# First attention of a four-part transformer step in blocks of half the queries and four heads

## Chip, cores and metric

The kernel runs on the eight cores of one Trainium2 chip, each core with the same program on its own share of the inputs. The metric is the device time in microseconds of the slowest core; the time before is the median of three runs. Engines are named as in the profile: PE is TensorE (PEld its weight loads), DVE VectorE, ACT ScalarE, POOL GpSimd, SP SyncE, whose queue issues all DMAs here.

## What is computed

Four residual parts follow one another on x of 2 x 1024 tokens x 128 channels: a causal attention, a mixture of experts, a second attention with decay, the mixture again. The change lies in the first:

```python
def _L0_attn_a_ref(x, Wq, bq, Wkd, bkd, Wku, bku, Wo, bo):      # H = 16 heads, D = 8
    q = (x @ Wq + bq).reshape(B, T, H, D)
    kv_latent = gelu(x @ Wkd + bkd)
    lat = kv_latent[..., :L] + kv_latent[..., L:]
    kv = lat @ Wku + bku
    k, v = kv[..., :C].reshape(B, T, H, D), kv[..., C:].reshape(B, T, H, D)
    attn = einsum('bqhd,bkhd->bhqk', q, k) / sqrt(D)
    attn = softmax(where(causal, attn, -inf))
    return einsum('bhqk,bkhd->bqhd', attn, v).reshape(B, T, C) @ Wo + bo
...
x = x + _L0_attn_a_ref(_layernorm(x), ...)
x = x + _L0_ffn_ref(_layernorm(x), ...)
x = x + _L0_attn_b_ref(_layernorm(x), ...)
x = x + _L0_ffn_ref(_layernorm(x), ...)
```

## The kernel before, in words

Each core computes the first attention for all 1024 tokens (eight tiles of 128) of its batch row. The 16 heads go in four groups of four. `attention_phase` writes out by hand, per engine, the order of all work; engines meet at semaphores, and each engine takes its own list in order.

For a group the work is of these kinds, and the words in italics are used below.

- *Score products* (kind "S", L1001): PE multiplies one query tile with up to 512 keys into one of three PSUM banks, called slots (six slots while the first group is made). VectorE takes the row maximum of each (L1172 without mask, L1178 with the causal mask) and frees the slot. A group has 40 slots of them.
- *Turn* (kind "MT", L1186, L1007, L1197): when all maxima of a group are there, VectorE reduces them, PE transposes them, VectorE scales them, and SP sends them by four DMAs (L975) into a row of `q_stack`, so that the next product subtracts the maximum by itself.
- *Transposed products* (kind "ST", L1026): keys times queries, again into three banks. ScalarE turns each into weights with one Exp (L1080) of 128x512. A *step* is four of these, one for each head; a group has nine steps, which cover the causal triangle: eight of the pieces lie on the diagonal.
- *Selection* (L1223): POOL sets the upper triangle of a diagonal piece to zero, for the four heads at once.
- *Value products* (kind "PV", L1040): PE multiplies the weights with the values and adds up in two banks, for the two halves of the queries. In PE's list they stand two steps behind the step's transposed products (`lag` = 2).
- At a group's end ScalarE copies the two banks out (L1055), PE transposes them ("ON", L1013), VectorE divides by the sums (L1201, L1204). The next group's first value product waits for that copy.
- *Own order* (`own_order`, L1099): each core owns two of the eight tiles, and 16 small POOL instructions (L1109, L1124, L1125) bring a group's result into an order in which these come first. `order_group` stands in POOL's list at step 3 of the group after; the last group's is done by VectorE (L1144, L1149).

Beside it the experts' weights are made: `raw_weights` is loaded in eleven batches of 128x1152 float32 with two buffers (SP, L967). ScalarE scales a batch in place (L1089) in one step and rounds it to half precision (L1094) in the next; POOL subtracts to get the low half (`split`, L1230), which frees the buffer for the next load.

The order on PE: all score products of group 0, its turn, twelve slots of the next group, and then the steps, between which further score products are spread by a cost table (`cost`, `AHEAD` = 12, `EARLY` = 0.6). A turn is put in only after some more of the step's items have passed:

```python
        if turn is not None and passed > turn:
            turned += 1
            order.append(("MT", turned, 0, 0))
```

Of the kernel before, what the change touches and what calls it, by code (L numbers as in the profile page):

```python
# [22 lines left out]
P = 128  # L23
# [6 lines left out]
HG = 4  # L30
# [55 lines left out]
def kernel_program(nc, ins, spread, out):  # L86
    with ExitStack() as whole:
# [41 lines left out]
        with ExitStack() as layer:  # L129
# [14 lines left out]
            with ExitStack() as scope:  # L144
                attention_phase(nc, phase("attention1", scope), CausalScores(w, q_stack, k_stack), w, v_group,
                                attn_first, bank, later=(later_loaded, len(later)),
                                aside=(ins["experts"], wh, wl, x_tok))
# [583 lines left out]
class CausalScores:  # L731

    query_tiles, scale = KT, D ** -0.5 / QS ** 2

    s_banks, ahead, early, lag = 3, 12, 0.6, 2

    def __init__(self, w, q_stack, k_stack):
        self.q_stack, self.k_stack = q_stack, k_stack

    def q(self, g, h):  # L740

        return self.q_stack[:, g, h, :]

    def k(self, g, h):

        return self.k_stack[:, g, :]

    def max_row(self, g, h):
        row = PITCH1 * h + ROWS1
        return self.q_stack[row:row + 1, g, h, :]  # L750

    def units(self):

        half = KT // 2
        units = []
        for h in range(HG):
            for i in range(half):

                n = (i + 1) * P
                ends = [(i, 0, 0), (i + half, BANK, 1)]
                for some in ([ends] if 2 * n <= BANK else [ends[:1], ends[1:]]):
                    pieces = [(h, tile, k0, k0 + n, x * n) for x, (tile, k0, _) in enumerate(some)]
                    places = [2 * tile + part for tile, _, part in some]
                    units.append((pieces, (h, places, n, ("causal", ALU.add, BANK - n))))
            for i in range(half, KT):
                units.append(([(h, i, 0, BANK, 0)], (h, [2 * i], BANK, None)))
        return units

    def banks(self):


        def seg(j, half, col):
            q0 = max(j * P, half * BANK)
            return j, j, q0, (half + 1) * BANK, col, col if q0 == j * P else None, False
        return [[seg(0, 0, 0)], [seg(0, 1, 0)], [seg(1, 1, 0)], [seg(2, 1, 0)], [seg(3, 1, 0)], [seg(4, 1, 0)],
                [seg(1, 0, 0), seg(3, 0, 384)], [seg(2, 0, 0), seg(6, 1, 256)], [seg(5, 1, 0), seg(7, 1, 384)]]
# [51 lines left out]
def attention_phase(nc, ph, scores, w, v_group, attn_tok, bank, later=None, aside=None, keys=None):  # L830
# [25 lines left out]
    attn = attn_tok  # L856
    if aside:
        experts, wh, wl, x_tok = aside
        attn = ph.sb("attn_first_order", [P, KT, NG, HG, D], F32)
        partial = ph.sb("partial", [P, 2, 3 * PAIRS_OF_TILES - 2, OWN, HG, D], F32)  # L860
        BATCH = 3
        BATCHES = (PAIRS + 1) // BATCH
        raw = ph.sb("raw_weights", [P, 2, BATCH * 3 * P], F32)

        def halves_of(b):
            part = slice(b * BATCH, (b + 1) * BATCH)
            return (h[:, part, :].rearrange("p e n -> p (e n)") for h in (wh, wl))
    JUNK = S_BANKS + ST_BANKS
    junk = ph.sb("junk", [P, JUNK, BANK], BF16)
    if keys:  # L870
        key_taken = ph.sb("k_high_of_low_rows", [P, keys.TAKEN, BANK], F16)
# [42 lines left out]
    for g in range(1, NG):  # L914

        todo += [("K", g, j, 0) for j in range(len(keys.jobs(g)) if keys else 0)]
        todo += [("S", g, u, 0) for u in range(NU)]
# [41 lines left out]
    with nc.Block() as block:  # L959
        @block.sync  # L960
        def _(sp):
            if aside:
# [6 lines left out]
                for b in range(2):  # L969
                    load(b)  # L970
# [732 lines left out]
```

## Time and profile before

| what | us |
|---|---|
| median of three runs (537.71 to 539.40) | 537.78 |
| the profiled execution's own time | 539.66 |
| its span on the slowest core (core 3; the others 531.1 to 534.7) | 537.9 |
| PE, DVE, ACT, POOL busy in the span | 438.3, 346.2, 305.5, 200.5 |

The first attention lies between 41 and 189 us of the span, that is 27% of it. A row of the timeline has the start, the length, the engine, the line, the operation, what it writes and reads, and how many instructions are merged; in brackets the idle time before it and what ended it. A length of several merged instructions is from the first start to the last end, and neighbours overlap a little, so the pace is read from one start to the next. A row of the stretches has the length, busy time and count of each engine, and PEclk, the granted clock of TensorE (1.00 is 2.4 GHz, 0.50 is 1.2 GHz).

### The profile page before, as it was taken

The numbers are of one execution on the slowest core, as the hardware profiler recorded it, in microseconds if no ns is written. First come the engines' busy times: TensorE is split into PE (matmuls) and PEld (weight loads), VectorE is DVE, ScalarE is ACT, GpSimd is POOL, SyncE is SP. The second block draws the span as 40 slices with busy tenths as digits, with TensorE's granted clock in tenths as the row PEclk, the third lists the DMA queues.
The fourth block names the chain that finished last, engine by engine and source line by source line (L and its number), as shares of the span: only waits on it lengthen the run. The fifth ranks groups of instructions, "written<-read, shape, count | busy, mean of one in ns | idle before, by whom it ended". The sixth has DMA issues, their size and how long they took to land. (4 is left out here: it accounts for less than half of the span.)

```text
span 537.9 us, 7978 instructions; the slowest of 8 cores (531.1 to 537.9 us)
## 1 busy us (share of the span) xinstructions
PE 438.3 (81%) x2615; PEld 209.3 (39%) x2615; DVE 346.2 (64%) x945; ACT 305.5 (57%) x562; POOL 200.5 (37%) x235
## 2 busy tenths in 40 slices
PE   0777699999888566999999999967466898865996
PEld 0322123334222253344444444423232544433885
DVE  3699999999600247597665656645787888116664
ACT  2480059989898434455455544535624865854564
POOL 3501004586764210355555555543400110210554
PEclk9987589999999967799999999996965999995898
DMA  4432002313200005300000000000010000000000
GB/s 118 130 78 89 1 1 67 108 49 104 76 0 1 0 2 155 87 1 1 0 1 1 2 0 1 0 1 1 1 39 0 1 2 1 1 2 0 2 1 12
DMA packets 9465, 15.32 MB, mean 28 GB/s; under 512 B 2096, under 2 KB 6576, under 8 KB 9104
## 3 DMA queue, kind: packets, MB, share of 16 engines
q1 hardware_dynamic: 9424, 14.81, 9.8%
q8 instruction: 21, 0.34, 0.3%
q14 instruction: 20, 0.16, 0.1%
HBM read 13.06 MB, written 0.13 MB: 25 GB/s over the span
## 5 line engine op out<-in xcount | busy, mean ns | idle before, releaser
L1080 ACT ACTIVATE prob_attention<-ps 128x512 f32<-128x512 f32 (+1 forms) x224 | 115.0, 592 | 56.4 <-PE ps L1026 55.9
L1580 POOL TENSOR_TENSOR hl_moe<-hidden_moe,hh_moe 128x512 f16<-128x512 f32 (+1 forms) x99 | 98.8, 998 | 100.5 <-ACT hh_moe L1426 99.4
L1426 ACT ACTIVATE hh_moe<-hidden_moe 128x512 f16<-128x512 f32 (+1 forms) x99 | 55.4, 559 | 83.7 <-DVE hidden_moe L1546 81.7
L1546 DVE TENSOR_TENSOR hidden_moe<-ps,gated_moe 128x512 f32<-128x512 f32 (+1 forms) x96 | 57.9, 603 | 62.1 <-DVE gated_moe L1538 48.5
L1001 PE MATMUL ps<-k_stack,q_stack 128*128 128x512 f16 (+3 forms) x304 | 83.9, 356 | 14.8 <-DVE k_stack L1194 3.6
L1026 PE MATMUL ps<-q_stack,k_stack 128*128 128x256 f16 (+3 forms) x352 | 73.0, 301 | 4.0 <-ACT prob_attention L1080 3.2
L1223 POOL TENSOR_SCALAR_AFFINE_SELECT prob_attention<-prob_attention 128x512 f32<-128x512 f32 x48 | 29.5, 635 | 121.9 <-ACT prob_attention L1080 121.9
L1255 PE MATMUL ps<-xl,wh 128*128 128x512 f16 (+1 forms) x198 | 71.0, 358 | 1.7 <-PEq L225 1.7
L1256 PE MATMUL ps<-xh,wl 128*128 128x512 f16 (+1 forms) x198 | 70.7, 357 | 0.0
L1257 PE MATMUL ps<-xh,wh 128*128 128x512 f16 (+1 forms) x198 | 70.6, 357 | 0.0
L1172 DVE TENSOR_REDUCE half_max_attention<-ps 128x1 f32<-128x512 f32 x96 | 62.5, 685 | 1.2 <-PE ps L1001 0.7
L1040 PE MATMUL ps<-prob_attention,v_group 128*32 128x256 f32 (+3 forms) x704 | 57.9, 435 | 5.7 <-ACT o_sum_attention L1055 4.3
L1538 DVE SCALAR_TENSOR_TENSOR gated_moe<-ps,act_g_moe 128x512 f32<-128x512 f32 (+1 forms) x96 | 57.0, 594 | 0.6 <-PE ps L1257 0.2
L1178 DVE CUSTOM_DVE_ANT_0 junk_attention<-ps,w_causal 128x128 bf16<-128x128 f32 (+3 forms) x128 | 54.7, 485 | 4.0 <-PE ps L1001 3.1
L1444 ACT ACTIVATE act_g_moe<-ps 128x512 f32<-128x512 f32 (+1 forms) x99 | 50.5, 510 | 4.6 <-PE ps L1257 4.6
L1001 PEld LDWEIGHTS ps<-k_stack,q_stack 128*128 128x128 f16 x304 | 26.6, 103 | 65.5 <-DVE half_max_attention L1178 25.6
L1026 PEld LDWEIGHTS ps<-q_stack,k_stack 128*128 128x128 f16 x352 | 30.3, 99 | 39.8 <-ACT prob_attention L1080 29.0
L1201 DVE RECIPROCAL inverse_attention<-ps 128x16 f32<-128x16 f32 (+1 forms) x12 | 2.8, 236 | 59.0 <-PE ps L1013 59.0
L1255 PE MATMUL ps<-hl_moe,wh 128*128 128x512 f16 (+1 forms) x99 | 34.6, 350 | 2.8 <-POOL hl_moe L1580 2.8
L1381 PE MATMUL ps<-comb_moe,w_pick 128*128 128x512 f16 (+1 forms) x96 | 33.9, 353 | 1.2 <-ACT comb_moe L1430 1.2
L1256 PE MATMUL ps<-hh_moe,wl 128*128 128x512 f16 (+1 forms) x99 | 34.6, 349 | 0.0
L1257 PE MATMUL ps<-hh_moe,wh 128*128 128x512 f16 (+1 forms) x99 | 34.6, 349 | 0.0
(150 smaller groups left out, 553.9 us busy)
## 6 DMA issues: line engine op xcount, KB each, us to landing
raw_weights_attention<-in_experts SPq DMA_DIRECT2D x11, 576.0 KB, 3.7
w_pick<-in_pick SPq DMA_DIRECT2D x1, 1024.0 KB, 14.6
q_stack<-q_flat SPq DMA_DIRECT2D x16, 64.0 KB, 2.0
w_k_decay<-in_k_decay SPq DMA_DIRECT2D x1, 960.0 KB, 10.9
w_b_wu<-in_b_wu SPq DMA_DIRECT2D x1, 864.0 KB, 7.4
x_first<-in_x SPq DMA_DIRECT2D x2, 256.0 KB, 4.0
x_tok<-in_x_own_order SPq DMA_DIRECT2D x1, 512.0 KB, 16.1
w_b_wq<-in_b_wq SPq DMA_DIRECT2D x1, 512.0 KB, 4.7
```

Of the source, the lines that this page charges most:

```text
L1001: last = nc.tensor.matmul(at[:, col:col + k1 - k0], scores.q(g, h)[:, i * P:(i + 1) * P], scores.k(g, h)[:, k0:k1], start=True, stop=True)
L1026: last = nc.tensor.matmul(dst[:, col:col + q1 - q0], scores.k(g, b)[:, j * P:(j + 1) * P], scores.q(g, b)[:, q0:q1], start=True, stop=True)
L1040: last = nc.tensor.matmul(bank(O_BANK + half)[32 * h:32 * h + 32, q0 - half * BANK:q1 - half * BANK], v_group[:, jv, g, h, :], prob[:, (g ...
L1080: nc.scalar.activation(prob[:, n % PROBS, h, 0:width], bank(S_BANKS + t % ST_BANKS)[:, 0:width], ACT.Exp, scale=scores.scale).then_inc(exp ...
L1172: last = nc.vector.tensor_reduce(maxima[:, places[0]:places[0] + 1], at[:, 0:width].rearrange("p (i w) -> p i w", w=width), AX.X, ALU.max)
L1255: nc.tensor.matmul(dst, high_w, low, start=first, stop=False)
L1256: nc.tensor.matmul(dst, low_w, high, start=False, stop=False)
L1257: return nc.tensor.matmul(dst, high_w, high, start=False, stop=last)
L1426: nc.scalar.activation(hh[:, u % RING, :], hidden[:, u % RING, :], ACT.Copy).then_inc(high_done, 1)
L1538: nc.vector.scalar_tensor_tensor(out=gated[:, u % RING, :], in0=bank(UP + u % 2)[:, 0:width], scalar=1.0 / (XS * WS), in1=act_g[:, u % RIN ...
L1546: nc.vector.tensor_tensor(hidden[:, u % RING, :], turn_bank("P", u)[:, 0:width], gated[:, u % RING, :], ALU.mult)\
L1580: nc.gpsimd.tensor_tensor(hl[:, u % RING, :], hidden[:, u % RING, :], hh[:, u % RING, :], ALU.subtract)\
```

## The change

A new function `causal_attention` takes the place of `attention_phase` for the first attention; `attention_phase` stays for the second. The kinds of work are the same, as are all products, Exps, maxima and selections. What is new:

1. The work goes in eight *blocks* of half the queries and one group: blocks 0 to 3 are the first 512 queries of the four groups (ten slots of score products, three steps of 4, 4 and 2 Exps), blocks 4 to 7 the second 512 (26 slots, seven steps, of 26 Exps). There are eight turns in place of four, each of 16 rows, and 32 DMAs of maxima in place of 16.
2. The two PSUM banks of the value products are used by the blocks in turn, and so is `o_sum`; a block's first value product waits for the copy of the block before the last.
3. The order is that of a new table (`AHEAD` = 14, `RATE` = 1.3): 14 items stand ahead of the first step, further ones between, and a block's turn stands in the list right behind its last score product. What a block needs is put in at the latest before its first transposed product.
4. ScalarE makes one pass for each batch of weights (scale and round); POOL does the multiplication in place and then the subtraction. A batch belongs to every third step: steps 2, 5, 8 up to 32 of all 40.
5. POOL's own order of group g stands behind the selection of step index 4 of block g + 5. SP's loads stand between the maxima of the blocks.

```diff
+    def steps(self, half):
+        h4 = range(HG)
+        first = half * self.HALF
+        before = [[[(h, j, 0, BANK, 0)] for h in h4] for j in range(first + 1)]
+        return before + [[[(h, first + 1, P, BANK, 0), (h, first + 3, 3 * P, BANK, 3 * P)] for h in h4],
+                         [[(h + x, first + 2, 2 * P, BANK, 2 * P * x) for x in range(2)] for h in h4[::2]]]
...
+    LAG, AHEAD, RATE = 2, 14, 1.3
...
+    todo = []
+    for b in range(1, NB):
+        todo += [("S", b, u, 0) for u in range(len(plan.units(blocks[b][0])))] + [("MT", b, 0, 0)]
+    span = sum(cost(n) for n in range(NS)) / RATE
...
+        for item in items:
+            first = item[0] == "ST" and steps[n][0] and steps[n][1] == 0
+            order += catch_up(todo.index(("MT", steps[n][0], 0, 0)) + 1 if first else 0)
+            order.append(item)
...
+            for b in range(NB):
+                sp.wait_ge(slot_free, number["MT", b, 0, 0] + 1)
+                for h, row in enumerate(plan.max_row(b)):
+                    sp.dma_start(row, max_neg[h * HALF:(h + 1) * HALF, b, :]).then_inc(max_loaded[b], 16)
+                while loads < BATCHES and batch_step(loads - 2) <= last_step[b] - 3:
+                    load(loads)
+                    loads += 1
...
-                            nc.scalar.activation(raw[:, b % 2, :], raw[:, b % 2, :], ACT.Copy, scale=WS)\
-                                .then_inc(raw_times, 1)
...
-                            nc.scalar.activation(next(halves_of(b)), raw[:, b % 2, :], ACT.Copy).then_inc(raw_high, 1)
+                        nc.scalar.activation(next(halves_of(k)), raw[:, k % 2, :], ACT.Copy, scale=WS).then_inc(raw_high, 1)
...
+            def split(k):
+                high, low = halves_of(k)
+                pool.wait_ge(raw_high, k + 1)
+                nc.gpsimd.tensor_scalar(raw[:, k % 2, :], raw[:, k % 2, :], WS, None, ALU.mult).then_inc(raw_times, 1)
+                pool.wait_ge(raw_times, k + 1)
+                nc.gpsimd.tensor_tensor(low, raw[:, k % 2, :], high, ALU.subtract).then_inc(raw_low, 1)
...
+            for n, (b, s, _) in enumerate(steps):
+                select(n)
+                if b > NG and s == LAG + 2:
+                    order_group(b - 1 - NG)
+                for k in range(BATCHES):
+                    if batch_step(k) == n:
+                        split(k)
```

How the lists of two engines change at the places that matter below. First POOL around a group's own order (names: `partial` and `attn_tok` are the own order's, `wl` is the low half of the weights). Before, in group 2:

```order
L1109 TENSOR_SCALAR partial_attention<-attn_first_order_attention,w_factors 128x64 x10
L1124 TENSOR_TENSOR attn_tok<-partial_attention 128x2x32
L1125 TENSOR_TENSOR partial_attention<-partial_attention 128x64
L1124 TENSOR_TENSOR attn_tok<-partial_attention 128x2x32
L1125 TENSOR_TENSOR partial_attention<-partial_attention 128x64
L1124 TENSOR_TENSOR attn_tok<-partial_attention 128x2x32
L1125 TENSOR_TENSOR attn_tok<-partial_attention 128x2x32
L1230 TENSOR_TENSOR wl<-raw_weights_attention,wh 128x1152
L1223 AFFINE_SELECT prob_attention<-prob_attention 128x4x128 x3
```

Now, in block 5, the same piece of POOL's list:

```order
L1115 AFFINE_SELECT prob_attention<-prob_attention 128x4x128 [waits exp_done_attention1]
L1013 TENSOR_SCALAR partial_attention<-attn_first_order_attention,w_factors 128x64 [waits slot_free_attention1]
L1013 TENSOR_SCALAR partial_attention<-attn_first_order_attention,w_factors 128x64 x9
L1028 TENSOR_TENSOR attn_tok<-partial_attention 128x2x32 [waits moved_by_pool_attention1]
L1029 TENSOR_TENSOR partial_attention<-partial_attention 128x64
...
L1029 TENSOR_TENSOR attn_tok<-partial_attention 128x2x32
L1122 TENSOR_SCALAR raw_weights_attention<-raw_weights_attention 128x1152 [waits raw_high_attention1,moved_by_pool_attention1]
L1124 TENSOR_TENSOR wl<-raw_weights_attention,wh 128x1152 [waits raw_times_attention1]
L1115 AFFINE_SELECT prob_attention<-prob_attention 128x4x128 [waits exp_done_attention1] x3
```

Before, the own order stood between the selections of a group's step 0 and its step 5. Now it stands behind the selection of the block's first diagonal step (index 4) and ahead of those of the next two (5 and 6); a multiplication is added to the split. In blocks 6 and 7 the same 16 instructions stand at the same place, without a split behind them.

Then PE at the first transposed product of block 4 (the first line is block 4's last score product, `row_max` its turn, `o_sum` block 2's "ON"):

```order
L924 MATMUL ps<-k_stack,q_stack 128x256
L930 MATMUL ps<-w_ident,row_max_attention1 16x128 [waits max_ready_attention1,slot_free_attention1]
L924 MATMUL ps<-k_stack,q_stack 128x512 [waits slot_free_attention1]
L935 MATMUL ps<-w_ident,o_sum_attention1 128x128 [waits o_ready_attention1,slot_free_attention1]
L935 MATMUL ps<-w_ident,o_sum_attention1 128x128 x3
L949 MATMUL ps<-q_stack,k_stack 128x512 [waits exp_done_attention1,max_loaded4_attention1]
```

Before, 34 rows lie between the turn of group 1 and its first transposed product; here one score product and one "ON" do.

## Rows read from the trace of the kernel before

**Rows 1.** Stretches: length; PE, PEld, DVE, ACT, POOL busy (count); PEclk; DMA share; GB/s.
```profile
42.00:72.00 30.00, 22.85 (x65) 5.87 (x62) 29.00 (x103) 0.70 (x1) 1.78 (x1) 0.63 0.12 41
72.00:144.00 72.00, 68.18 (x468) 25.59 (x466) 67.42 (x234) 66.49 (x112) 41.29 (x52) 1.00 0.25 75
144.00:181.00 37.00, 32.12 (x247) 10.30 (x247) 1.37 (x6) 32.38 (x61) 20.85 (x38) 1.00 0.01 1
```

**Rows 2.** Instructions by line and form, 42 to 190 us: busy us, mean ns of one.
```profile
L1223 POOL TENSOR_SCALAR_AFFINE_SELECT prob_attention<-prob_attention 128x512 f32<-128x512 f32 x32 | 19.7, 635 | 49.1 <-ACT prob_attention L1080 49.1
```

**Rows 3.** Timeline from the first maxima to the first Exp.
```profile
42.41 0.29 DVE L1178 CUSTOM_DVE_ANT_0 junk_attention<-ps,w_causal 128x128 bf16<-128x128 f32 x1 [0.80 <-PE ps L1001]
...
48.10 0.28 DVE L1178 CUSTOM_DVE_ANT_0 junk_attention<-ps,w_causal 128x128 bf16<-128x128 f32 x1
...
51.38 2.48 DVE L1172 TENSOR_REDUCE half_max_attention<-ps 128x1 f32<-128x512 f32 x4
...
65.25 0.22 DVE L1186 TENSOR_REDUCE row_max_attention<-half_max_attention 128x32 f32<-128x64 f32 x1
...
66.24 0.29 DVE L1178 CUSTOM_DVE_ANT_0 junk_attention<-ps,w_causal 128x128 bf16<-128x128 f32 x1
66.33 2.84 SPq L975 DMA_DIRECT2D q_stack<-max_neg_attention  x4
...
71.71 0.59 PE L1026 MATMUL ps<-q_stack,k_stack 128*128 128x512 f16 x2
...
72.12 5.00 ACT L1080 ACTIVATE prob_attention<-ps 128x512 f32<-128x512 f32 x10 [29.42 <-PE ps L1026]
```

**Rows 4.** Timeline of POOL around group 1's own order.
```profile
111.62 4.17 POOL L1109 TENSOR_SCALAR partial_attention<-tn_first_order_attention,w_factors 128x64 f32<-128x64 f32 x10
...
117.90 2.38 POOL L1230 TENSOR_TENSOR wl<-raw_weights_attention,wh 128x1152 f16<-128x1152 f32 x1
120.23 0.64 POOL L1223 TENSOR_SCALAR_AFFINE_SELECT prob_attention<-prob_attention 128x512 f32<-128x512 f32 x1
```

**Rows 5.** Timeline of the last turn of maxima.
```profile
143.35 1.16 ACT L1094 ACTIVATE wh<-raw_weights_attention 128x1152 f16<-128x1152 f32 x1
...
144.40 1.09 ACT L1080 ACTIVATE prob_attention<-ps 128x512 f32<-128x512 f32 x2
...
144.54 0.28 DVE L1197 TENSOR_SCALAR max_neg_attention<-ps 32x128 f16<-32x128 f32 x1 [0.45 <-PE ps L1007]
```

**Rows 6.** Timeline of the last steps and of the end.
```profile
172.22 0.82 PE L1026 MATMUL ps<-q_stack,k_stack 128*128 128x512 f16 x4
...
172.65 2.06 ACT L1080 ACTIVATE prob_attention<-ps 128x512 f32<-128x512 f32 x4 [0.33 <-PE ps L1026]
...
175.05 2.07 ACT L1080 ACTIVATE prob_attention<-ps 128x512 f32<-128x512 f32 x4 [0.34 <-PE ps L1026]
...
179.86 1.09 ACT L1080 ACTIVATE prob_attention<-ps 128x512 f32<-128x512 f32 x2 [0.34 <-PE ps L1026]
...
182.38 1.07 PE L1040 MATMUL ps<-prob_attention,v_group 128*32 128x384 f32 x16 [1.34 <-POOL prob_attention L1223]
...
185.40 0.26 DVE L1201 RECIPROCAL inverse_attention<-ps 128x16 f32<-128x16 f32 x1 [18.66 <-PE ps L1013]
...
185.90 0.25 DVE L1201 RECIPROCAL inverse_attention<-ps 128x16 f32<-128x16 f32 x1
...
188.32 0.48 DVE L1144 SCALAR_TENSOR_TENSOR attn_tok<-tn_first_order_attention,w_factors,partial_attention 128x64 f32<-128x64 f32 x2
```

**Rows 7.** Stretches where the granted clock of PE changes (columns as in rows 1).
```profile
62.00:66.00 4.00, 0.65 (x5) 0.35 (x4) 3.44 (x9) 0.00 (x0) 0.00 (x0) 0.50 0.00 0
66.00:70.00 4.00, 3.80 (x11) 0.88 (x9) 3.97 (x18) 0.00 (x0) 0.00 (x0) 0.50 0.01 2
...
184.00:188.00 4.00, 1.06 (x8) 0.86 (x8) 2.43 (x11) 0.59 (x2) 0.00 (x0) 0.88 0.00 0
188.00:192.00 4.00, 2.64 (x12) 2.44 (x13) 0.83 (x5) 1.20 (x2) 0.00 (x0) 0.50 0.02 4
```

More of the change, by code:

```diff
@@ L728, in take, with __init__, blocks, columns @@
                                          bias=self.w["factors"][:, CK2:CK2 + 1])
[L731 to L737, printed above, removed]
+class CausalBlocks:
+    HALF = KT // 2
+    def __init__(self, q_stack, k_stack):
         self.q_stack, self.k_stack = q_stack, k_stack
[L740 to L756, printed above, removed]
+    def blocks(self):
+        return [(half, g) for half in range(2) for g in range(NG)]
+    def columns(self, half):
+        return slice(half * BANK, (half + 1) * BANK)
+    def max_row(self, b):
+        half, g = self.blocks()[b]
+        return [self.q_stack[PITCH1 * h + ROWS1:PITCH1 * h + ROWS1 + 1, g, h, self.columns(half)] for h in range(HG)]
+    def units(self, half):
@@ L757, in units @@
         units = []
         for h in range(HG):
[L759 to L766, printed above, removed]
@@ L767, in units @@
-            for i in range(half, KT):
-                units.append(([(h, i, 0, BANK, 0)], (h, [2 * i], BANK, None)))
-        return units
[L771 to L778, printed above, removed]
+            if half:
+                units += [[(h, i, 0, BANK, 0, False)] for i in range(self.HALF)]
@@ new lines, in units @@
+            for some in ([3], [0, 2]):
+                col, pieces = 0, []
+                for i in some:
+                    n = (i + 1) * P
+                    pieces.append((h, i, half * BANK, n, col, True))
+                    col += n
+                units.append(pieces)
+            if h % 2:
+                units.append([(h - 1, 1, half * BANK, 2 * P, 0, True), (h, 1, half * BANK, 2 * P, 2 * P, True)])
+        return units
+    def steps(self, half):
[4 more added lines that the diff above has]
+                         [[(h + x, first + 2, 2 * P, BANK, 2 * P * x) for x in range(2)] for h in h4[::2]]]
@@ L827, in banks, with attention_phase @@
                 [at(5, 0), at(6, own)], [at(7, 0)]]
-def attention_phase(nc, ph, scores, w, v_group, attn_tok, bank, later=None, aside=None, keys=None):
+def attention_phase(nc, ph, scores, w, v_group, attn_tok, bank, keys):
     ident = w["ident"]
@@ L914, in attention_phase @@
     for g in range(1, NG):
-        todo += [("K", g, j, 0) for j in range(len(keys.jobs(g)) if keys else 0)]
+        todo += [("K", g, j, 0) for j in range(len(keys.jobs(g)))]
         todo += [("S", g, u, 0) for u in range(NU)]
@@ L961, in _ @@
         def _(sp):
-            if aside:
-                def load(b):
-                    if b >= 2:
-                        sp.wait_ge(raw_low, b - 1)
-                    sp.dma_start(raw[:, b % 2, :], experts[:, b * BATCH * 3 * P:(b + 1) * BATCH * 3 * P])\
-                        .then_inc(raw_loaded[b % 2], 16)
-                for b in range(2):
-                    load(b)
             for g in range(NG):
@@ L975, in _ @@
                     sp.dma_start(scores.max_row(g, h), max_neg[h * QT:(h + 1) * QT, g, :]).then_inc(max_loaded[g], 16)
-                if aside:
-                    for b in range(2, BATCHES):
-                        if 2 * b // (NS - 1) == g:
-                            load(b)
         @block.tensor
         def _(pe):
-            if later:
-                pe.wait_ge(later[0], 16 * (later[1] + 1))
             for kind, g, a, b in order:
```

364 lines of the change are left out of this document (274 added, 90 removed).

## The prediction

> **What bounds the kernel now.** I read the stretches first. From 42 to 72 us VectorE alone is full (29.00 of 30): the first group's maxima, while ScalarE has 0.70 us of work. From 72 to 144 us PE (68.18 of 72), VectorE (67.42) and ScalarE (66.49) are all nearly full. From 144 to 181 us VectorE has nothing left, and PE and ScalarE pass the remaining Exps back and forth (32.12 and 32.38 of 37) [rows 1]. Second, the timeline of the start, for the price of a maximum: four heads take VectorE from 42.41 to 65.25, 5.71 us a head; the masked ones of a head, two of each width, from 48.10 to 51.38, so 1.64 for one half of the queries; a turn from 65.25 to 66.24, 0.99; the first Exp starts at 72.12 [rows 3]. Third, POOL's timeline, as selections stand in its list behind other work [rows 4]. Last, the ends: the last turn at 144.54 [rows 5], the last Exp done at 180.95 (179.86 and 1.09), the own order at 188.80 (188.32 and 0.48) [rows 6]. The sum below carries these four marks over to the new order: first Exp, last turn, last Exp, own order.
>
> **1. The start.** Block 0 needs 16 masked maxima, 4 x 1.64 = 6.6 us, and a turn: 42.4 + 6.6 + 1.0 = 50.0. But in PE's new list block 1's maxima and turn also stand ahead of the first transposed product: another 7.6, VectorE at 57.6. Block 0's row has landed by then: in the old start 5.4 us at most went by from the first DMA of maxima (66.33) to the first product (71.71), and 50.0 + 5.4 = 55.4 [rows 3]. Behind that turn PE has three slots of score products at the lower clock (0.50 from 62 to 70 us in the old start [rows 7]), some 1.3 us, then the product: first Exp at about 59.2 in place of 72.1, **12.9 earlier**.
>
> **2. To the last turn.** Here the list of PE has all score products left and 106 of the 144 transposed products; VectorE's work decides. 16 heads of 5.71 are 91.4; 13.1 are done, 78.3 are left; six turns of 0.99 are 5.9; six divisions of 0.50 (185.40 to 185.90 [rows 6]) are 3.0: 87.2 us. PE has some 80: 106 products at 0.2 (four in 0.82), 28 steps of value products at 1.0 (1.07 less the overlap), six of them half, 121 score slots at about 0.24, as some hold two products, and 5 for turns and "ON" [rows 6]. ScalarE has 106 Exps at 0.50 (ten in 5.00 [rows 3]), nine passes of 1.05 (143.35 to 144.40 [rows 5]) and six copies at 0.5, 65 us. So the eleven ScalarE passes that go (11 x 1.05 = 11.6 us) I cost at nothing: VectorE's and PE's work hides them, and only if both fell under 77 us would they count. The second accumulator bank goes in at nothing too; what it removes is part of the loss that follows. In the old order VectorE had 91.4 - 22.8 - 5.9 = 62.7 of maxima between 72.1 and 144.5, three turns and four divisions, 67.7 in 72.4 us: it lost 4.7 us to waits. I keep that loss: 57.6 + 87.2 + 4.7 = 149.5.
>
> To this come four new waits, which I find in the new lists.
> - Block 2's row: its DMAs stand in SP's queue behind a load of weights that waits for the first split. That split ends 4.8 us after block 0's last Exps, which is about when block 2's turn is done (a 1.05 pass, then POOL's 1.4 and 2.33, below); with the row's own 4.8 it lands after some 9.8 us, while PE needs it after ten slots, a turn and two slots, 8.8: **1.0**.
> - Block 4: its turn and its first transposed product have between them one score product and one "ON". The row is under way at least 2.84 us (four issues) and at most 5.4 [rows 3]; I take 4.8, since the last DMA must land after its issue. VectorE has 1.1 us to do meanwhile: **3.7**.
> - Block 5's row has four products, a step's value products and six score slots as cover, some 3.8 us: **1.0**.
> - POOL in block 5. Let t be the end of the Exps of the first diagonal step. POOL selects (0.61), does group 0's own order, 6.28 (111.62 to 117.90), multiplies the batch, subtracts, 2.33 (117.90 to 120.23), and only then makes the next step's two selections, 1.22: the value products that wait for these can start at t + 11.8. That a selection waits its turn is seen at 120.23, where it starts as the split ends with no idle time shown [rows 4]. The multiplication isn't in the trace: bounds are 1.0 (no cheaper than half the subtraction) and 2.4 (as much as it); I take 1.4, the selection's 0.635 for 512 columns [rows 2] carried to 1152. PE is there after eight products, nine score products and two steps' value products, t + 5.6. It stands for 6.2 us, VectorE with it after the three slots that are full, and gets the next slot 1 us after PE goes on: **6.0**.
>
> The Trainium skill (GPSIMD Engine Reference, Engine selection) advises VectorE for elementwise work, as GpSimd is about two times slower on two inputs, but calls one-input operations roughly line-rate. By its clock of 1.2 GHz the multiplication would be 0.96 us, an estimate, and the sum 0.4 us less; no run here shows it yet.
>
> Last turn: 149.5 + 11.7 = 161.2, in place of 144.5, **16.7 later**.
>
> **3. To the last Exp.** 38 Exps are left, paced as the old last steps, 2.40 for four (172.65 to 175.05), waits of 0.34 included [rows 6]: 22.8, and two passes at 1.05 and a copy at 0.5 make 25.4. In block 6 POOL again has the own order between the selections; it starts late there, as the split of the step before (3.7 us behind a 1.05 pass) ends after that step's Exps: the next step's selections are done at t + 9.6, ScalarE has work until t + 5.5 and gets its next product at t + 11: **5.0**. Last Exp at 161.2 + 30.4 = 191.6, so this part is 6.0 us shorter than the old 36.4.
>
> **4. The end.** It was 7.85. One block in place of a whole group has one selection, half the value products, one copy, one "ON" and one division less: 2.3 less, 5.55. But in block 7 the own order stands ahead of the last three selections: they end at t + 0.61 + 6.28 + 1.83 = t + 8.7, and the last value products at t + 9.9; by the Exps alone (2.40 and 1.0 later) it would be t + 4.8: **5.1**. So 10.65, 2.8 longer. That such a wait reaches PE at the end is seen in the old order: the last value products start after 1.34 us of waiting for POOL [rows 6].
>
> **The sum.** 16.7 - 6.0 + 2.8 = 13.5 (the start's 12.9 is in the first term). Before own order ends at 188.8, now at 202.3. What follows is unchanged, so the span goes from 537.9 to 551.4, and the execution's own 539.66 to 553.2. That execution is 1.9 above the median of 537.78; against the median I forecast **551.3**.
>
> **Rivals.**
>
> *The own order is covered.* If PE comes to the value products of the second diagonal step later than POOL's last selection (12 us after the first step's Exps in block 5, 9.6 in block 6, 8.7 at the end), the three POOL waits (6.0, 5.0, 5.1) are nothing, and the sum is 13.5 - 16.1 = -2.6: 535.2. With the other new waits (5.7) gone as well it is 529.5. For it: the old order had the same 6.3 us jobs, and PE's one wait for POOL that these rows show is 1.34 at the end [rows 6]. Against: they stood between the selections of step 0 and step 5 then, and now two steps of some 3 us or less must cover 8.7 and more. Chance 0.12.
>
> *Only POOL's waits count.* If the old loss of 4.7 and the three waits for rows (5.7) go, as two accumulators and shorter groups of maxima keep VectorE fed, it is 13.5 - 10.4 = 3.1: 540.9. With the wait in block 5 halved too (3.0), as PE may come late there, it is 537.9, about the time of before. For it: VectorE was busy 67.42 of 72 in the old middle [rows 1]. Against: the turns are twice as many, and three rows have little cover. Chance 0.08.
>
> *The clock falls in the new holes.* In the old start PE was busy 0.65 of 4 us at a clock of 0.50, then 3.80 of 4 still at 0.50, which is 1.2 GHz; at the end, with 1.06 of 4 busy, the clock was 0.88 and then 0.50 [rows 7]. Three holes (blocks 4, 5 and 6) that are each followed by such a stretch of 4 us at half speed cost 2.0 us each where PE sets the pace, 6.0 in all: 557.3. For it: the holes of 4 to 6 us are like those of the rows. Against: the old middle stayed at 1.00 throughout, its own short waits included [rows 1], and PE has some slack to VectorE. Chance 0.20. The Trainium skill (TensorE: Matmul & The Clock Gate, HAM oscillation) describes waits between bursts of products that bring the clock down each time; by it all three holes would cost.
>
> *The start doesn't move.* If the first transposed product came only after more of the list, the 12.9 would shrink; but the list is fixed, and nothing else stands ahead of it.
>
> **Chances and range.** The forecast as summed has 0.60, the clock 0.20, both slower; covered 0.12, faster; 0.08 within 0.3% (1.6 us, about what a measurement of this kernel tells from no change). The range goes from 538.0, which leaves out the covered case and half of the undecided one, to 560.0, the clock's 557.3 with the dearest multiplication (1.0) and the longest row of block 4 (0.6) and 1 us for POOL's starts.
>
> **What would show it.** The first Exp at about 59; PE idle before block 4's first transposed product for 3 to 5 us, released by a DMA; three stretches of 4 to 7 us where PE's value products wait for POOL's selection, in blocks 5, 6 and 7, with the own order ahead of them in POOL's timeline; the last turn at 157 to 165 and the own order's end near 202. I would be wrong if VectorE has no gap in block 5, or if the last value products follow the last Exp by less than 3 us.

## The result, and the profile after

The changed kernel takes 565.63 us (median, 564.34 to 566.38) beside 537.75 for the kernel before: ratio 1.0517, 95% interval 1.0498 to 1.0536, so 27.9 us slower. The forecast was 551.3 (538 to 560): the direction was right, the loss is twice the 13.5 that the sum gave, and the time lies outside the range.

**Marks.** The sum was carried by four marks of the first attention. Each core enters the stage with ScalarE's load of its table, so that row is the zero of the marks; in the kernel before it is this one:

```profile
41.41 1.28 ACT L1080 ACT_TABLE_LOAD   x1 [2.24 <-PEq L404]
```

In the changed kernel, on its slowest core (core 5), the timeline has for the table, the first Exp, the last turn, the last Exps and the end of the own order:

```profile
38.76 1.28 ACT L990 ACT_TABLE_LOAD   x1 [2.25 <-PEq L403]
56.98 1.09 ACT L990 ACTIVATE prob_attention<-ps 128x512 f32<-128x512 f32 x2 [16.95 <-PE ps L949]
...
170.78 0.28 DVE L1091 TENSOR_SCALAR max_neg_attention<-ps 16x128 f16<-16x128 f32 x1 [0.45 <-PE ps L930]
...
201.99 2.07 ACT L990 ACTIVATE prob_attention<-ps 128x512 f32<-128x512 f32 x4 [0.34 <-PE ps L949]
...
216.12 0.48 DVE L1047 SCALAR_TENSOR_TENSOR attn_tok<-tn_first_order_attention,w_factors,partial_attention 128x64 f32<-128x64 f32 x2
```

The marks of before are those of [rows 3, 5, 6], less 41.41; those of after are these rows, less 38.76:

| us after the table | before | after | moved | forecast |
|---|---|---|---|---|
| first Exp starts | 30.71 | 18.22 | -12.5 | -12.9 |
| last turn | 103.13 | 132.02 | +28.9 | +16.7 |
| last Exp done | 139.54 | 165.30 | +25.8 | +10.7 |
| own order ends | 147.39 | 177.84 | +30.5 | +13.5 |

The whole loss arises here. On the other seven cores the own order ends 175.0 to 177.1 us after the table, where before all eight had 147.4 to 148.1, so it isn't one core's. Core 5's span, 564.2, is 26.3 above the old 537.9: 30.5 from this table, less 2.65 by which this core enters the stage sooner, less 1.5 in everything that follows. The start did what it should. The way to the last turn costs 12 us more than forecast; the stretch from there to the last Exp is 3.1 shorter where 6.0 was forecast, the end 4.7 longer where 2.8 was.

**POOL's list.** The groups of instructions on POOL in this stage, each shape apart (busy us and mean ns of one; then idle time before them and what ended it):

```profile
L1122 POOL TENSOR_SCALAR raw_weights_attention<-raw_weights_attention 128x1152 f32<-128x1152 f32 x11 | 34.4, 3124 | 29.1 <-ACT wh L998 29.0
L1124 POOL TENSOR_TENSOR wl<-raw_weights_attention,wh 128x1152 f16<-128x1152 f32 x11 | 26.1, 2371 | 0.9
L1115 POOL TENSOR_SCALAR_AFFINE_SELECT prob_attention<-prob_attention 128x512 f32<-128x512 f32 x32 | 19.7, 634 | 40.0 <-ACT prob_attention L990 39.8
L1013 POOL TENSOR_SCALAR partial_attention<-tn_first_order_attention,w_factors 128x64 f32<-128x64 f32 x30 | 12.5, 441 | 0.0
L1028 POOL TENSOR_TENSOR attn_tok<-partial_attention 128x64 f32<-128x64 f32 x9 | 2.9, 318 | 0.7
```

The multiplication takes 3124 ns, where the forecast took 1.4 us, with 2.4 us as the upper bound. It is dearer than the subtraction behind it, which reads two inputs. Other engines' work is not the reason: from 149.25 to 152.37 us PE, VectorE and ScalarE are busy 0.00 us, and the multiplication there takes 3.12 as well. In block 5, where the forecast saw the longest wait, POOL's timeline is:

```profile
142.35 0.63 POOL L1115 TENSOR_SCALAR_AFFINE_SELECT prob_attention<-prob_attention 128x512 f32<-128x512 f32 x1 [3.87 <-ACT prob_attention L990]
142.97 4.16 POOL L1013 TENSOR_SCALAR partial_attention<-tn_first_order_attention,w_factors 128x64 f32<-128x64 f32 x10
...
149.25 3.12 POOL L1122 TENSOR_SCALAR raw_weights_attention<-raw_weights_attention 128x1152 f32<-128x1152 f32 x1
152.45 2.36 POOL L1124 TENSOR_TENSOR wl<-raw_weights_attention,wh 128x1152 f16<-128x1152 f32 x1
154.77 1.81 POOL L1115 TENSOR_SCALAR_AFFINE_SELECT prob_attention<-prob_attention 128x512 f32<-128x512 f32 x3
```

The order is the forecast's: one selection, the own order (142.97 to 149.16), multiplication, subtraction, then the three selections that the next two steps need. The waits of PE that end with POOL, and the longest of three that end with a DMA, from its timeline (the wait stands in brackets):

```profile
97.66 0.61 PE L949 MATMUL ps<-q_stack,k_stack 128*128 128x512 f16 x1 [3.15 <-DMA q_stack<-max_neg_attention]
...
128.53 0.64 PE L966 MATMUL ps<-prob_attention,v_group 128*32 128x256 f32 x8 [1.61 <-POOL prob_attention L1115]
...
156.13 1.93 PE L966 MATMUL ps<-prob_attention,v_group 128*32 128x384 f32 x16 [8.45 <-POOL prob_attention L1115]
...
179.52 1.07 PE L966 MATMUL ps<-prob_attention,v_group 128*32 128x512 f32 x8 [2.08 <-POOL prob_attention L1115]
...
186.98 1.93 PE L966 MATMUL ps<-prob_attention,v_group 128*32 128x384 f32 x16 [5.85 <-POOL prob_attention L1115]
...
208.98 2.79 PE L966 MATMUL ps<-prob_attention,v_group 128*32 128x384 f32 x24 [4.95 <-POOL prob_attention L1115]
```

The three waits for POOL that the forecast priced at 6.0, 5.0 and 5.1 are 8.45, 5.85 and 4.95; two more that it didn't have are 1.61 in block 4, where a batch's split stands ahead of the last selection, and 2.08 in block 6, where another split does. In sum 22.9 in place of 16.1. The row of block 4 is waited for 3.15 us, where 3.7 was forecast; the rows of blocks 2 and 5, forecast at 1.0 each, 0.69 and 0.58.

**The clock.** Stretches of 4 us around the holes (columns as in [rows 1]; PEclk is the sixth group):

```profile
96.00:100.00 4.00, 2.34 (x11) 0.68 (x15) 0.69 (x1) 1.19 (x2) 3.10 (x2) 0.62 0.03 5
100.00:104.00 4.00, 4.00 (x21) 1.40 (x14) 2.20 (x7) 1.09 (x2) 0.00 (x0) 0.53 0.49 147
...
152.00:156.00 4.00, 0.00 (x0) 0.00 (x0) 0.00 (x0) 0.00 (x0) 3.92 (x5) 0.50 0.00 0
156.00:160.00 4.00, 3.87 (x23) 1.67 (x24) 1.36 (x7) 0.08 (x1) 0.57 (x1) 0.50 0.44 147
...
188.00:192.00 4.00, 4.00 (x25) 0.95 (x18) 0.00 (x0) 2.07 (x4) 3.92 (x2) 0.50 0.00 0
208.00:212.00 4.00, 2.79 (x24) 1.11 (x24) 0.00 (x0) 0.18 (x1) 1.42 (x3) 0.50 0.02 4
```

After each hole PE is full again (4.00, 3.87 and 4.00 us of 4) while the granted clock is 0.53, 0.50 and 0.50, which is the lower level of 1.2 GHz. Behind the two shorter waits, of 1.61 and 2.08 us, it stays at 1.00 (128 to 132 and 180 to 184 us). The old middle had 1.00 as a whole [rows 1].

### The profile page after: what moved, and what is told of

It is laid out like the page before. It is cut to its first block and busy times, and to the rows that moved or that the text cites. A ratio compares the mean times of both kernels' runs of the same rounds, so it can differ in the third digit from the quotient of the medians.

```text
span 564.2 us, 8037 instructions; the slowest of 8 cores (560.0 to 564.2 us)
## 1 busy us (share of the span) xinstructions
PE 442.1 (78%) x2619; PEld 212.1 (38%) x2619; DVE 348.9 (62%) x953; ACT 295.9 (52%) x551; POOL 234.8 (42%) x246
## 5 line engine op out<-in xcount | busy, mean ns | idle before, releaser
L990 ACT ACTIVATE prob_attention<-ps 128x512 f32<-128x512 f32 x144 | 76.5, 606 | 74.1 <-PE ps L949 73.9
L1077 DVE CUSTOM_DVE_ANT_0 junk_attention<-ps,w_causal 128x512 bf16<-128x512 f32 (+3 forms) x128 | 55.1, 487 | 16.5 <-PE ps L924 15.8
L966 PE MATMUL ps<-prob_attention,v_group 128*32 128x512 f32 (+3 forms) x384 | 43.4, 547 | 22.9 <-POOL prob_attention L1115 22.9
L924 PE MATMUL ps<-k_stack,q_stack 128*128 128x512 f16 (+1 forms) x192 | 55.8, 374 | 4.3 <-PEq L403 3.3
L949 PE MATMUL ps<-q_stack,k_stack 128*128 128x512 f16 (+2 forms) x192 | 51.7, 353 | 6.4 <-DMA q_stack<-max_neg_attention 4.4
L1411 ACT ACTIVATE prob_attention<-ps 128x512 f32<-128x512 f32 (+1 forms) x80 | 39.5, 567 | 16.7 <-PE ps L1357 16.3
L1082 DVE TENSOR_REDUCE half_max_attention<-ps 128x1 f32<-128x512 f32 x64 | 41.5, 685 | 10.7 <-PE ps L924 10.6
L1122 POOL TENSOR_SCALAR raw_weights_attention<-raw_weights_attention 128x1152 f32<-128x1152 f32 x11 | 34.4, 3124 | 29.1 <-ACT wh L998 29.0
## 6 DMA issues: line engine op xcount, KB each, us to landing
w_k_decay<-in_k_decay SPq DMA_DIRECT2D x1, 960.0 KB, 11.8
```

The lines of the kernel that those rows point to most:

```text
L924: last = nc.tensor.matmul(at[:, col:col + width], q_stack[:, g, h, t * P:(t + 1) * P], k_stack[:, g, k0:k0 + width], start=True, stop=True)
L949: last = nc.tensor.matmul(dst[:, col:col + q1 - q0], k_stack[:, g, j * P:(j + 1) * P], q_stack[:, g, h, half * BANK + q0:half * BANK + q1] ...
L990: nc.scalar.activation(prob[:, n % PROBS, i, 0:width], bank(S_BANKS + t % ST_BANKS)[:, 0:width], ACT.Exp, scale=scale).then_inc(exp_done, 1)
L1077: last = nc.vector.tensor_tensor_reduce(out=junk[:, n % JUNK, col:col + width], in0=at[:, col:col + width], in1=w["causal"][:, BANK - widt ...
```

## Experiments

Parts of the change undone or moved, one at a time first. The ratios are to the kernel before, with 95% intervals.

**e1, the own order a step sooner in POOL's list**, ahead of the block's first selection:

```diff
-                if b > NG and s == LAG + 2:
+                if b > NG and s == LAG + 1:
```

> The own order of groups 0 to 2 stands in POOL's list one step earlier, ahead of the selections of the block's three diagonal steps; all else as in the changed kernel (565.6). Theory (POOL's list holds the value products back): in block 5 the wait of 8.45 us shrinks to about 2, as only the split (3.13 + 2.36) is still between the selections; in blocks 6 and 7 the waits go; the clock does not fall after them. -6.5 - 5.5 - 5.1 and 2 to 5 for the clock: 541 to 549. Rival (eight blocks with eight turns cost the time, POOL only shares the blame): only the end's 5 us come back, 559 to 562.

552.3 us, ratio 1.0264 [1.0234, 1.0295]: 13.3 below the changed kernel, between the two expectations. PE's waits for POOL's selections in this stage fall from 22.9 us in five to 10.4 in four; that in block 5 is 4.47, with the split alone in front, and one of 3.98 is left in block 6.

**e2, the multiplication back on ScalarE**, which runs two passes for each batch again:

```diff
-  nc.scalar.activation(next(halves_of(k)), raw[:, k % 2, :], ACT.Copy, scale=WS).then_inc(raw_high, 1)
+  nc.scalar.activation(raw[:, k % 2, :], raw[:, k % 2, :], ACT.Copy, scale=WS).then_inc(raw_times, 1)
+  act.wait_ge(raw_times, k + 1)
+  nc.scalar.activation(next(halves_of(k)), raw[:, k % 2, :], ACT.Copy).then_inc(raw_high, 1)
...
-  nc.gpsimd.tensor_scalar(raw[:, k % 2, :], raw[:, k % 2, :], WS, None, ALU.mult).then_inc(raw_times, 1)
-  pool.wait_ge(raw_times, k + 1)
```

> The multiplication of the weights goes back to ScalarE (two passes in one step), POOL only subtracts; own order at its place in the changed kernel. Theory: the split is 3.1 us shorter, which shortens the waits in blocks 5 and 6 by 3.1 each, and ScalarE's two more passes in the last part cost up to 2.1: 560 to 563. Rival (POOL as a whole is too full, 34 us of multiplications delay all selections): -10 or more, below 556.

559.57 us, ratio 1.0403 [1.0364, 1.0442]: 6.1 below the changed kernel, at the edge of the theory's 560, although ScalarE has eleven passes more. PE's waits for POOL are 13.9 us in three; block 5's is 4.12.

**e3, block 4's maxima and turn ahead of block 3's second step**, so that its row is there in time:

```diff
-            order += catch_up(todo.index(("MT", steps[n][0], 0, 0)) + 1 if first else 0)
+            ahead = item[0] == "ST" and item[2] == 0 and steps[n][0] == 3 and steps[n][1] == 1
+            order += catch_up(todo.index(("MT", steps[n][0] + ahead, 0, 0)) + 1 if first or ahead else 0)
```

> All maxima and the turn of block 4 are put ahead of the second step of block 3, two steps earlier in PE's list; all else as in the changed kernel. Theory: PE's wait of 3.15 us for the row of block 4 goes, and with it the stretch at half clock behind it (96 to 104 us), 3 to 6 us in all, less up to 2 us that ScalarE waits in block 3: 560 to 563. Rival (PE's wait there is covered, since later waits for POOL end at the same time): no change, 565 to 566.

564.28 us, ratio 1.0487 [1.0460, 1.0515]: 1.4 below the changed kernel, nearer to the rival's 565 than to the theory's 563. PE's wait for the row is gone, but VectorE's gap is not. In the changed kernel it stands 3.44 and 2.14 us for score products there, here 4.57 and 0.63:

```profile
98.60 0.69 DVE L1083 TENSOR_REDUCE half_max_attention<-ps 128x1 f32<-128x512 f32 x1 [4.57 <-PE ps L925]
```

**e4, the kernel before with part 4 of the change alone** (one ScalarE pass for each batch, the multiplication on POOL; blocks and order as before):

```diff
-                        if n % 2 == 0:
-                            nc.scalar.activation(raw[:, b % 2, :], raw[:, b % 2, :], ACT.Copy, scale=WS)\
-                                .then_inc(raw_times, 1)
-                        else:
-                            act.wait_ge(raw_times, b + 1)
-                            nc.scalar.activation(next(halves_of(b)), raw[:, b % 2, :], ACT.Copy).then_inc(raw_high, 1)
+                        if n % 2:
+                            nc.scalar.activation(next(halves_of(b)), raw[:, b % 2, :], ACT.Copy, scale=WS)\
+                                .then_inc(raw_high, 1)
...
+                nc.gpsimd.tensor_scalar(raw[:, b % 2, :], raw[:, b % 2, :], WS, None, ALU.mult).then_inc(raw_times, 1)
+                pool.wait_ge(raw_times, b + 1)
```

> The kernel before, with part 4 of the change alone: one ScalarE pass per batch, POOL multiplies and subtracts. Theory (POOL's multiplication of 3.13 us is the dear part): in every second step POOL has 5.5 us of split beside the selections and the own orders, nearly all of its time between 80 and 150 us, and value products wait for selections: slower by 0 to 8, 538 to 546. Rival (ScalarE was full in the middle, so each of eleven passes of 1.05 that goes counts): faster by 5 to 11, 527 to 533.

555.65 us, ratio 1.0337 [1.0307, 1.0366]: 17.4 slower than before, which neither expectation allowed. Its stretches (columns as in [rows 1]; POOL is the fifth busy time):

```profile
82.00:92.00 10.00, 9.42 (x70) 3.53 (x62) 9.68 (x36) 8.56 (x16) 9.31 (x5) 1.00 0.18 59
92.00:102.00 10.00, 7.45 (x67) 3.46 (x64) 6.89 (x23) 5.38 (x10) 9.92 (x7) 1.00 0.18 62
...
112.00:122.00 10.00, 9.61 (x61) 3.04 (x59) 9.57 (x36) 7.32 (x14) 9.75 (x15) 1.00 0.27 93
122.00:132.00 10.00, 5.76 (x34) 1.92 (x35) 4.54 (x14) 3.84 (x7) 9.75 (x10) 0.81 0.16 48
```

PE's waits for POOL in the stage (us in total, times, the longest), in the kernel before and in e4, and one of e4's two longest from PE's timeline:

```profile
PE ps L1040 <- POOL prob_attention L1223: 1.3, 1, 1.3
```

```profile
PE ps L1040 <- POOL prob_attention L1218: 14.9, 7, 4.2
...
129.61 1.93 PE L1040 MATMUL ps<-prob_attention,v_group 128*32 128x512 f32 x8 [4.24 <-POOL prob_attention L1218]
```

POOL is the bound: it is busy 84.59 us of 92 from 82 to 174, where in the kernel before it is 58.55, and PE stands 13.6 us longer for it; where the rest of the 17.4 goes was not traced. In front of the selections that end this wait its timeline has the own order, to 123.21, the multiplication at 123.31 and the subtraction at 126.51. The theory had named this, POOL full and value products waiting for selections, but put it at 0 to 8 us.

**e5, e1 and e2 together** (both edits above):

> The changed kernel with the own order ahead of the selections (as in the first run) and the multiplication back on ScalarE (as in the second). Theory: POOL's list is what was mis-sized, and each of the two took about 4 us from block 5's wait of 8.45. If the two gains add (13.3 and 6.1 of 565.6), the time is 543 to 548, PE waits for POOL less than 4 us in all, and the clock after the holes of blocks 5 and 6 is 0.8 or more. Rival 1: both shorten the same wait and PE next waits for something else (VectorE, rows), 550 to 553. Rival 2: nothing but POOL stood against the order by blocks, 533 to 538, as the recorded sum gives with POOL's waits taken out.

543.59 us, ratio 1.0103 [1.0082, 1.0125]. The two gains add and a little more: 22.0 where 13.3 and 6.1 make 19.4. PE waits for POOL 0.3 us in all. So POOL's list is 22.0 of the 27.9. Against the kernel before, as measured beside e5 (538.27), 5.3 are left to the order by blocks. What is left shows first in VectorE's waits up to the last turn (what was waited for, us in total, times, the longest):

```profile
DVE half_max_attention L1084 <- PE ps L924: 11.2, 14, 3.5
DVE junk_attention L1079 <- PE ps L924: 3.8, 7, 1.0
DVE max_neg_attention L1093 <- PE ps L930: 3.3, 7, 0.6
```

and then in the stretch around block 4's turn (VectorE is the third busy time):

```profile
84.00:104.00 20.00, 15.62 (x106) 5.92 (x99) 13.25 (x39) 11.14 (x20) 7.22 (x6) 0.83 0.19 60
```

VectorE waits for PE 18.3 us in these three groups and is busy 13.25 us of 20 there. From the first Exp to the last turn it is idle 18.8 us of 103.3, in the kernel before 5.0 of 72.4; the sum had 10.4, the old 4.7 and 5.7 for rows.

**e6** is e5 with e3's edit; **e9** is e6 with the own order of blocks 5 and 6 behind the block's last selections; **e10** is e9 with the value products three steps behind the Exps:

```diff
-                if b > NG and s == LAG + 1:
+                if b > NG and s == (steps_of[b] - 1 if b < NB - 1 else LAG + 1):
...
-    LAG, AHEAD, RATE = 2, 14, 1.3
+    LAG, AHEAD, RATE = 3, 14, 1.3
```

> The fifth kernel with block 4's maxima and turn ahead of block 3's second step (the third run's edit). Theory: the row of block 4 costs its 3 us and a stretch at the lower clock once POOL doesn't wait behind it, so 2 to 4 us less than the fifth kernel. Rival: as in the third run, where it gave 1.4, VectorE's work sets the last turn and the hole only moves: 0 to 1.5 less.

> The sixth kernel with the own order of blocks 5 and 6 behind the block's last selections in place of ahead of the first. Theory: no selection in these blocks has the 6.3 us job ahead of it, so PE's waits for POOL in blocks 5 and 6 are under 0.5 us, and the time is 0 to 4 us below the sixth kernel's. Rival: ahead of the first selection the job is free already (it starts at step 3, a step before the first selection), and behind the last it delays the next block's splits, with it the loads and rows in SP's queue: 0 to 3 us above.

> The ninth kernel with the value products three steps behind the Exps in place of two. Theory, if what is left is PE waiting for Exps and selections: 2 to 6 us below the ninth kernel. Rival, if VectorE's maxima set the last turn: within 1.5 of the ninth kernel, or above it by up to 2, as the last value products come later.

e6: 543.33 us, 1.0094 [1.0076, 1.0113], e3's rival again. e9: 543.79 us, 1.0102 [1.0082, 1.0122]; PE waits for POOL 0.8 us, once (e6: 0.3), and the time is e6's: POOL no longer decides. e10: 549.83 us, 1.0216 [1.0192, 1.0241], above both expectations; its trace has a wait of PE for POOL of 4.1 us and one of VectorE for PE of 7.2. Why the longer lag makes them was not followed up.

**e11, e12 and e13: the list's pace and the turns**, all from e5. e11 lets the score products come at 1.6 in place of 1.3, so that block 4's turn isn't reached by one forced run. e12 does so until block 3's end and goes on at 0.8 of it. e13 also moves a block's turn behind the next value products in PE's list, where these stand early enough ahead of the block's first transposed product:

```diff
-    LAG, AHEAD, RATE = 2, 14, 1.3
+    LAG, AHEAD, RATE = 2, 14, 1.6
...
+    at_4 = sum(cost(n) for n in range(3 * NG))
+    rest = 0.8
...
-        upto = max(needed, min(len(todo), int(AHEAD + (len(todo) - AHEAD) * passed / span)))
+        share = passed / span if passed < at_4 else (at_4 + (passed - at_4) * rest) / span
+        upto = max(needed, min(len(todo), int(AHEAD + (len(todo) - AHEAD) * share)))
...
+    for b in range(1, NB):
+        at, first = order.index(("MT", b, 0, 0)), order.index(("ST", at_step[b, 0], 0, 0))
+        behind = [n for n in range(at + 1, first - 12) if order[n][0] == "PV"][:1]
+        if behind:
+            order.insert(behind[0], order.pop(at))
```

> The fifth kernel (POOL's two parts undone) with the list's pace of score products at 1.6 in place of 1.3. At 1.3 all that are left of block 4's have to come in one run ahead of its first transposed product, and the two steps behind hold none: in the ninth kernel VectorE stands 4.6 us there. At 1.6 the block's turn falls ahead of that point by itself, and the last turn comes some two steps earlier. Theory 1, VectorE's gaps set the mark of the last turn: that gap under 1.5 us, the last turn 5 to 8 us earlier, the tail longer by 2 to 4, in sum 2 to 4 below the fifth kernel's 543.6. Theory 2, PE is the bound from block 4 on (7.2 of 8 us busy from 104 to 160): no change within 1.5. Rival: the longer tail, where VectorE is idle, costs more than it gains, 1 to 4 above.

> The same at 1.6 only until block 3's end, then 0.8 of it, so that the later turns stand where they stood at 1.3 or a little ahead. Theory 1: the gap is gone and the tail is as in the fifth kernel: 3 to 6 below it, 537.5 to 540.5, about the time of before. Theory 2, PE is the bound: within 1.5 of the fifth kernel.

> The twelfth with each turn (blocks 1 to 7) one step's value products later in PE's list, so that PE doesn't stand while VectorE ends the block's maxima. In the fifth kernel PE waits 11.6 us in eight turns for the row of maxima and 16.3 for the maxima before it, 3.5 a turn where before has four turns. Theory, the doubled number of turns is what is left of the loss: PE's waits in turns under 5 us for the row and 3 to 6 us below the twelfth kernel, at or under 538. Rival, VectorE has its next maxima in the slots meanwhile and PE has slack: within 1.5 of the twelfth.

e11: 545.09 us, 1.0126 [1.0111, 1.0141]. The gap is gone and the last turn comes 13.4 us sooner than in e5 (145.53 less the table's 37.48, against 160.23 less 38.76), but from there to the last Exp it takes 43.3 us against 25.7: the rival, the longer tail costs more than the gap gave. e12: 539.79 us, 1.0026 [1.0011, 1.0040], theory 1, 3.8 below e5. e13: 536.87 us, 0.9971 [0.9957, 0.9984], 2.9 below e12, just short of the theory's 3, and 0.3% below before, about the least that a measurement of this kernel can tell. The stretch from 84 to 104 us in e12:

```profile
84.00:104.00 20.00, 17.87 (x133) 6.66 (x131) 18.78 (x57) 14.86 (x25) 9.11 (x9) 1.00 0.10 31
```

PE's waits for the row of maxima in e12, and then in e13 (us in total, times, the longest):

```profile
PE ps L933 <- DVE row_max_attention L1093: 12.8, 8, 3.7
```

```profile
PE ps L938 <- DVE row_max_attention L1098: 5.9, 3, 3.7
```

VectorE is busy 18.78 of 20 in place of 13.25, and the granted clock there is 1.00 in place of 0.83. From e12 to e13 eight waits of 12.8 us in all become three of 5.9, of which 3.7 is block 0's and 1.9 block 1's, at the start. e13's gain isn't VectorE's: its last turn comes 113.7 us after the table, e12's 112.8, but from there to the last Exp's end it takes 28.3 us, e12 32.2.

**e14, e13 with the batches of weights earlier**; the two that ran behind the last turn (e13: 156.97 and 164.53 us, the turn at 153.15) come ahead of it and beside it (141.44 and 150.08, the turn at 150.91):

```diff
-        return 3 * k + 2
+        return (2, 5, 8, 11, 13, 15, 17, 19, 21, 25, 27)[k]
```

> The thirteenth with the eleven batches of weights at steps 2, 5, 8, 11, 13, 15, 17, 19, 21, 25 and 27 in place of 2, 5, ... 32, so that none of ScalarE's four passes of 1.17 us fall behind the last turn, where the thirteenth's trace has ScalarE busy 7.6 to 8.0 of 8 us, but two of them at 157 and two at 164.5. Theory, ScalarE is the bound of the last stretch and has 1 to 2 us of 8 to spare before it: 3 to 4.5 us below the thirteenth kernel's 536.9, that is 532.4 to 534, and 0.8 to 1.2% below before. Rival, the middle is as full as the tail and the passes only move: within 1 of the thirteenth.

537.5 us, 0.9986 [0.9964, 1.0007]: the rival. Two batches' passes, four of 1.17, fewer in the tail bring nothing that can be measured; but PE waits for POOL 1.8 us in two here (e13: 0.3), so what the passes alone are worth is not shown.

## Why the prediction was half right

**The start**: right, -12.5 for -12.9. Of the signs the forecast named, PE's wait for block 4's row and the three waits for POOL in blocks 5, 6 and 7 are there, and so is VectorE's gap in block 5, 9.89 us to 158.64. Out of bounds are block 5's wait (8.45, forecast 4 to 7) and the marks: the last turn at 170.8 in place of 157 to 165, the own order's end at 216.6 in place of 202.

**POOL's price**: the step that failed first. "The multiplication isn't in the trace: bounds are 1.0 (no cheaper than half the subtraction) and 2.4 (as much as it); I take 1.4". It is 3.12. The upper bound assumed that an operation with one input can't take longer than one with two, and the value came from the selection's row. Rows of the same kind stood in view: ten scaled products of the own order in 4.17 [rows 4], 0.42 each at 64 columns. The groups of the kernel before have that form and a two-input one at the same width:

```profile
L1109 POOL TENSOR_SCALAR partial_attention<-tn_first_order_attention,w_factors 128x64 f32<-128x64 f32 x30 | 12.5, 444 | 6.8 <-DVE tn_first_order_attention L1204 6.8
L1124 POOL TENSOR_TENSOR attn_tok<-partial_attention 128x64 f32<-128x64 f32 x9 | 2.9, 319 | 0.7
```

The ratio is 1.39, and 1.39 times the subtraction's 2.38 [rows 4] would have given 3.3. The estimate of 0.96 us by the Trainium skill (GPSIMD Engine Reference, Engine selection), which calls one-input operations roughly line-rate, doesn't hold for this form either: the mean of the eleven is 3124 ns; the measurement decides.

**POOL's waits**: right in place and cause, wrong in size. 16.1 was forecast for three. PE's five waits are 22.9, and moving the one part and undoing the other gives 22.0 back (e5). In block 5 PE comes 5.3 us after the Exps, forecast 5.6, and goes on after 13.8, forecast 11.8; 1.7 of that is the multiplication. The rival "the own order is covered" is refuted by e1: moving it gains 13.3.

**Part 4 at no gain**: "I cost at nothing" is not contradicted for the passes that go: in e2 eleven passes more cost less than they give, and e14 gains nothing; no run takes them away without giving POOL the multiplication. What was not asked is what POOL had left to give: e4 shows that on the old order, where PE's one wait for a selection had been 1.3, 3.12 us eleven times fill the engine and cost 17.4. In the order by blocks, with the own order out of the way, the multiplication costs 8.7 (e1 less e5).

**VectorE's loss**: the second step that failed. "I keep that loss" of 4.7, plus 5.7 for rows. With POOL's parts undone the sum is 13.5 - 16.1 = -2.6; e5 measures +5.3, so 7.9 us of the miss of 14.4 remain without POOL's waits. They lie before the last turn: e5's is at 121.5 us after the table, 18.3 later than before, where the sum without POOL's wait has 10.7. The row of block 4 was sized right (3.15 for 3.7), but e3 and e6 show that taking that wait away gives 1.4 and 0.3: VectorE's gap is made by the list, which brings block 4's last score products in one run and then has almost none for two steps. e12 takes the gap away by the pace and gains 3.8; e13 takes most of the turns' waits away and gains 2.9, behind the last turn. In e12 the last turn is at 152.72 less 39.93, 9.7 later than before. The 10.7 was thus a fair price for the blocks with a better pace, not with this one. The rival that only POOL's waits count, with VectorE's loss and the rows at nothing, fails with it.

**The clock**: the rival given 0.20 had its mechanism right: the clock fell in the holes, beside the waits and not in place of them. After the holes that end at 97.7, 156.1 and 187.0 us PE worked at 0.50 to 0.53; at the end too, where the last 24 value products take 2.79 us (1.50 in e1, where the wait ahead of them is 0.31), and the end is 4.7 longer, not 2.8, though its wait for POOL is 4.95 as forecast (5.1). The Trainium skill (TensorE: Matmul & The Clock Gate, HAM oscillation) has the clock fall with such waits between bursts; the trace agrees in all of these. The price of 6.0 is not borne out: of the miss of 14.4, 7.9 are what e5 still has, with its own slow stretch behind block 4's wait, and 6.8 the longer waits for POOL, which together leave nothing over. The end alone shows 1.3 (2.79 less 1.50). What the clock costs in all was not separated: no run keeps the holes and the full clock.

**Chances and range**: the upper end of 560.0 did put the clock's 6.0 and a multiplication 1.0 us dearer into one sum. The time lies above it by two terms that had no such room: the multiplication beyond its bound, with two more waits for POOL, and VectorE's loss, kept at 4.7 and 5.7 while the list was a new one.

## What to carry to other kernels

Price a new instruction by a row of the same form on the same engine, scaled by a row of another form at both widths, before taking bounds from other forms: rows of the kernel before would have given 3.3 for the 3.12. Before giving an engine more work, add up what stands ahead of each thing that another engine waits for: POOL's five groups above are 95.6 us of the stage's 178, and still the selections behind 5.5 or 11.8 us of other jobs stopped PE and, through it, VectorE. Where a list is paced by a share of the whole and corrected at due points, look for the forced run and for the empty steps behind it: two constants of the pace were worth 3.8 us here, turns placed one step's value products later 2.9.

## What the runs showed of the hardware

POOL's product with one number, 128 x 1152 in f32 in place, takes 3.12 us, with the compute engines beside it at work or idle, and its subtraction of two inputs at that width 2.37; at 64 columns the product with a factor takes 0.44 and a sum of two 0.32. And a full PE isn't a fast one: from 156 to 160 us its busy time is 3.87 of 4 at a granted clock of 0.50.
